# Input transfers regrouped, drain reordered with a late division, and one PSUM read split, in an attention-pooling kernel

## The edit

- The constants come in four transfers in place of two: first (three layer 1 weight blocks and the queries of octets 0 and 1), second (the fourth block, the biases and all queries), third (layer 2 weights), rest (layer 3 weights and mask constants), with the keys of octets 0, 1 and 2 between them. The bias matmuls move behind the heads of octet 0, and VectorE makes w_query between its weights for octets 0 and 1.
- ScalarE reads the first half of the layer 2 banks, pairs 0 and 2, in two operations with a semaphore step each. pool_keys waits for each of the two banks by itself.
- In the drain octet 28 is shared out to four separate banks ahead of layer 3 of octet 30 and pooled before the last masked scores. Octets 30 and 31 are shared out from the exponentials, not yet divided by their total; the inverse totals are spread by eight small matmuls, and one VectorE operation multiplies the last two octets at the end. Two idle matmuls of 400 columns stand in place of one of 512. The shares of octet 31 wait for the pooling of octet 29, where they waited for that of octet 30.

```diff
             sp.dma_start(w[:], first).then_inc(first_in, 16)
             load_keys(0)
+            sp.dma_start(q[:], second).then_inc(second_in, 16)
             load_keys(1)
+            sp.dma_start(w2[:], third).then_inc(third_in, 16)
+            load_keys(2)
             sp.dma_start(c[:], rest).then_inc(rest_in, 16)
-            load_keys(2)
...
-            biases()
             for step in range(OCTETS):
                 layer1_heads(step)
+                if step == 0:
+                    biases()
...
             def layer2_heads(g):
...
                 wait(pe, pool_ready, shared_by(g))
-                wait(pe, h2_ready, 2 * g - 1)
+                if shared_by(g) == 0:
+                    wait(pe, h2_ready, 3 * g - 1)
...
             layer2_tails(LAST)
-            layer3(LAST - 1)
             pe.wait_ge(pool_ready, LAST_MIXED + 2)
             share_out(LAST_MIXED + 2)
+            pe.wait_ge(logits_free, 1)
+            layer3(LAST - 1)
             layer3(LAST)
             share_out(LAST_MIXED + 3)
             pe.wait_ge(pool_ready, LAST_MIXED + 3)
-            nc.tensor.matmul(head_ps[:, 0], idle[:, 0:128], idle[:], start=True, stop=True)
+            for n in range(2):
+                nc.tensor.matmul(tail_ps[:, 0:LATE_WARM], idle[:, 0:128], idle[:, 0:LATE_WARM], start=True, stop=True)
             share_out(LAST - 1)
-            pe.wait_ge(pool_ready, LAST)
+            pe.wait_ge(pool_ready, LAST - 1)
+            inverses_out()
             share_out(LAST)
...
+            def inverses_out():
+                pe.wait_ge(inv_ready, GROUPS)
+                for p in range(PAIRS):
+                    rows = slice(QUAD * p, QUAD * (p + 1))
+                    for o in range(MOST):
+                        nc.tensor.matmul(bank_of(p)[:, T + o:T + o + 1], share[rows, o].rearrange("j s e -> j (s e)"),
+                                         inv_total[rows, 0:1], start=True, stop=True, skip_group_check=True)
...
+            def layer2_out(g):
...
+                for p in (0, 2):
+                    nc.scalar.activation(h2[:, g % H2_SLOTS, p], bank_of(p)[:, 0:T],
+                                         ACT.Relu, bias=b2_col).then_inc(h2_ready, 1)
+                if g < LAST:
                     wait(act, pool_half, shared_by(g + 1))
                 slot = h2[:, g % H2_SLOTS].rearrange("p (r c) t -> p r c t", r=2)
-                nc.scalar.activation(slot[:, :, col], pair_ps[:, 2 * col:2 * col + 2, 0:T],
-                                     ACT.Relu, bias=b2_col).then_inc(h2_ready, 1)
+                nc.scalar.activation(slot[:, :, 1], pair_ps[:, 2:4, 0:T], ACT.Relu, bias=b2_col).then_inc(h2_ready, 1)
...
-                    if p == 0 and g <= LAST_MIXED:
-                        dve.wait_ge(h2_ready, 2 * (g + SHARE_LAG - 1) + 1)
+                    if p in (0, 2) and g <= LAST_MIXED:
+                        dve.wait_ge(h2_ready, 3 * (g + SHARE_LAG - 1) + 1 + p // 2)
...
             pool_keys(LAST_MIXED + 1, (0, 2))
+            pool_keys(LAST_MIXED + 2, (3, 0, 1, 2))
             masked_scores(GROUPS - 1)
-            pool_keys(LAST_MIXED + 2, (1, 3, 0, 2))
+            pool_keys(LAST_MIXED + 3, (0, 1), done=False)
             inverse(GROUPS - 1)
-            pool_keys(LAST_MIXED + 3, (1, 3, 0, 2))
-            pool_keys(LAST_MIXED + 4, (1, 3, 0, 2))
-            pool_keys(LAST_MIXED + 5, (1, 3, 0, 2))
+            pool_keys(LAST_MIXED + 3, (2, 3))
+            pool_keys(LAST - 1, range(PAIRS))
+            pool_keys(LAST, range(PAIRS))
+            dve.wait_ge(pool_ready, OCTETS)
+            last_two = pooled[:, LAST - 1:OCTETS].rearrange("p o (r c) -> p c r o", r=2)
+            inverses = pair_ps[:, :, T:T + MOST].rearrange("p (c r) o -> p c r o", c=2)
+            nc.vector.tensor_tensor(last_two, last_two, inverses, ALU.mult).then_inc(divided, 1)
```

More of the change, by code:

```diff
@@ L29 @@
 WARM_UPS = 2
+LATE_WARM = 400
 STORED_FIRST = 24
@@ L35 @@
 SHARED_AT = T
-W1_AT, BIAS_AT = 0, 4 * WCOLS
+W1_AT, EARLY_AT = 0, 3 * WCOLS
+FIRST = EARLY_AT + FIRST_OWN * PAIRS
+W1_Q_AT, BIAS_AT = 0, WCOLS
 QUERY_AT = BIAS_AT + 3
-FIRST = QUERY_AT + OCTETS * PAIRS
+SECOND = QUERY_AT + OCTETS * PAIRS
 W2_AT, W2T_AT = 0, H2_PAD
-W3_AT = W2T_AT + SIDES * H2_PAD
+THIRD = W2T_AT + SIDES * H2_PAD
+W3_AT = 0
 IOTA_AT = W3_AT + MOST * QUAD
@@ L44, with build @@
 REST = PICK_AT + MOST * SIDES
-def build(nc, keys_t, first, rest, lengths, pooled_out, query_out):
+def build(nc, keys_t, first, second, third, rest, lengths, pooled_out, query_out):
     ctx = ExitStack()
@@ L60, in build @@
         w = sbuf("w", [128, FIRST])
+        q = sbuf("q", [128, SECOND])
+        w2 = sbuf("w2", [128, THIRD])
         c = sbuf("c", [128, REST])
@@ L84, in build @@
         pooled = sbuf("pooled", [128, OCTETS, PAIRS])
[L86 to L90, removed]
+        w1_k, w1_diff, w1_prod = (w[:, W1_AT + n * WCOLS:W1_AT + (n + 1) * WCOLS] for n in range(3))
+        q_early = w[:, EARLY_AT:FIRST].rearrange("p (g n) -> p g n", g=FIRST_OWN)
+        w1_q = q[:, W1_Q_AT:BIAS_AT]
+        b1_head, b1_tail, b2_col = (q[:, BIAS_AT + n:BIAS_AT + n + 1] for n in range(3))
+        q_all = q[:, QUERY_AT:SECOND].rearrange("p (g n) -> p g n", g=OCTETS)
+        w2_head = w2[:, W2_AT:W2T_AT]
+        w2_tail = w2[:, W2T_AT:THIRD]
         w3 = c[:, W3_AT:IOTA_AT].rearrange("p (o j) -> p o j", o=MOST)
@@ L98, in build @@
         out_ps = psum("out_ps", [128, 512])
-        first_in, rest_in, lengths_in = (sem(n) for n in ("first_in", "rest_in", "lengths_in"))
+        first_in, second_in, third_in, rest_in, lengths_in = (
+            sem(n) for n in ("first_in", "second_in", "third_in", "rest_in", "lengths_in"))
         key_in = [sem(f"key_in{g}") for g in range(OCTETS)]
@@ L127, in build @@
         pool_ready = sem("pool_ready")
+        logits_free = sem("logits_free")
+        divided = sem("divided")
         pool_out = sem("pool_out")
@@ L156, in in_turns, with outside @@
         def in_turns(g):
-            return g in (LAST_MIXED + 1, LAST_MIXED + 2)
+            return g == LAST_MIXED + 1
+        def outside(g):
+            return g in (LAST_MIXED + 2, LAST - 1)
         def shared(g, p):
@@ L163, in shared @@
                 return head_ps[:, p // 2, T * (p % 2):T * (p % 2 + 1)]
-            if g == LAST - 1:
+            if outside(g):
                 return (head_ps[:, 0], head_ps[:, 1], tail_ps, out_ps)[p][:, 0:T]
@@ L186, in _ @@
             sp.dma_start(pooled_out[:, 0:STORED_FIRST], pooled[:, 0:STORED_FIRST]).then_inc(pool_out, 16)
-            sp.wait_ge(pool_ready, OCTETS)
+            sp.wait_ge(divided, 1)
             sp.dma_start(pooled_out[:, STORED_FIRST:OCTETS], pooled[:, STORED_FIRST:OCTETS]).then_inc(pool_out, 16)
@@ L194, in _ @@
             pool.wait_ge(first_in, 16)
+            pool.wait_ge(second_in, 16)
             pool.wait_ge(w1_ready, 1)
@@ L243, in biases @@
                 pe.wait_ge(w1_ready, 2)
-                pe.wait_ge(first_in, 16)
+                pe.wait_ge(second_in, 16)
                 for r in range(2):
@@ L250, in biases @@
                 for p in range(PAIRS):
-                    last = nc.tensor.matmul(tail_ps[QUAD * p:QUAD * (p + 1), 0:OCTETS], w_query[:, HEAD:WCOLS],
+                    last = nc.tensor.matmul(out_ps[QUAD * p:QUAD * (p + 1), 0:OCTETS], w_query[:, HEAD:WCOLS],
                                             q_all[:, :, p], start=True, stop=True)
@@ L274, in layer1_tails @@
             def layer1_tails(g):
-                if g == 0:
-                    pe.wait_ge(bias_ready, 2)
                 for p in range(PAIRS):
@@ L288, in layer2_heads @@
                 if g == 0:
-                    pe.wait_ge(rest_in, 16)
+                    pe.wait_ge(third_in, 16)
                     pe.wait_ge(bias_ready, 2)
                 wait(pe, pool_ready, shared_by(g))
-                wait(pe, h2_ready, 2 * g - 1)
+                if shared_by(g) == 0:
+                    wait(pe, h2_ready, 3 * g - 1)
                 for col in range(2):
                     if col == 1:
-                        wait(pe, h2_ready, 2 * g)
+                        wait(pe, h2_ready, 3 * g)
                     for s in range(SIDES):
@@ L313, in layer3 @@
                 if g >= LAST - 1:
-                    pe.wait_ge(h2_ready, 2 * g + 2)
+                    pe.wait_ge(h2_ready, 3 * g + 3)
+                if g == 0:
+                    pe.wait_ge(rest_in, 16)
                 if o == 0:
@@ L329, in share_out @@
                         pe.wait_ge(prob_ready, k + 1)
-                    else:
-                        pe.wait_ge(prob_act, k - GROUPS + 3)
+                    elif k == GROUPS - 2:
+                        pe.wait_ge(prob_act, 1)
+                    else:
+                        pe.wait_ge(exp_ready, GROUPS)
+                spread = expo if k == GROUPS - 1 else prob[:, k % 2]
                 for p in (0, 2, 1, 3) if in_turns(g) else range(PAIRS):
```

(94 more changed lines are left out.)

## What the kernel has to compute

```
q = broadcast_to(query[:, None, :], keys.shape)
din_all = concatenate([q, keys, q - keys, q * keys], axis=-1)      # 256 inputs
h = relu(din_all @ W1 + b1)                                        # 80 units
h = relu(h @ W2 + b2)                                              # 40 units
scores = transpose(h @ W3 + b3)
scores = where(arange(T) < seq_len, scores, -2.0 ** 32 + 1)
out = softmax(scores) @ keys
return concatenate([out, query], axis=-1)
```

## Where the time went without the edit

| | |
|---|---|
| time, median of 3 runs | 125.85 us (125.69 to 126.08) |
| profiled execution: its time, and the span of its slowest core | 126.01 us, 124.2 us |
| busy: PE, VectorE, ScalarE, GpSimd | 115.1, 86.8, 81.7, 70.5 us |
| PE busy from 12 to 108 us | 95.9 of 96.0 us |
| PE busy from 112 to 116, 116 to 120, 120 to 124.2 us | 2.4, 2.7, 1.1 us |
| granted clock of PE in those three stretches | 0.95, 0.50, 0.50 |
| transfers: w, c, keys of one octet | 257.5, 230.0, 400.0 KB |
| layer 2 read by ScalarE (128x400), tail read (128x200) | 594, 422 ns |

### Profiler output for the unedited kernel

One profiled execution on the slowest core, in us unless ns is written; L12 is line 12 of the kernel. 1 busy time (PEld: TensorE's weight loads), 2 busy tenths in 40 slices (PEclk: granted clock), 3 DMA queues, 4 the chain that ended last, 5 costly groups with the idle time before them and its releaser, 6 DMA issues.

```text
span 124.2 us, 5246 instructions; the slowest of 8 cores (121.5 to 124.2 us)
## 1 busy us (share of the span) xinstructions
PE 115.1 (93%) x2070; PEld 70.6 (57%) x2070; DVE 86.8 (70%) x409; ACT 81.7 (66%) x198; POOL 70.5 (57%) x82
## 2 busy tenths in 40 slices
PE   5969999999999999999999999999999999997750
PEld 2246656666666666666666666666666666653220
DVE  1722346787878888888888888888887878784533
ACT  4046768786868686868787786868686868673100
POOL 0099999999999988677685858585840000000000
PEclk9999999999999999999999999999999999999655
DMA  3899985444444433443343444444500000000000
GB/s 88 193 260 308 295 320 161 132 140 128 137 131 124 144 117 73 119 155 118 123 133 125 133 135 137 135 137 132 157 1 5 0 21 3 5 0 0 0 0 5
DMA packets 5495, 14.07 MB, mean 113 GB/s; under 512 B 992, under 2 KB 1248, under 8 KB 5472
## 3 DMA queue, kind: packets, MB, share of 16 engines
q1 hardware_dynamic: 5472, 13.75, 37.6%
HBM read 13.61 MB, written 0.13 MB: 111 GB/s over the span
## 4 chain that ended last, share of the span: by engine, by line
PE 88%; DMA 5%; DVE 3%; issue 1%; SPq 1%; DVEq 0%
PE head_ps L268 21%; PE pair_ps L299 19%; PE pair_ps L307 14%; PE out_ps L318 12%; PE tail_ps L278 9%; PE pair_ps L336 8%; DMA keys<-keys_t 5%; PE head_ps L336 3%; DVE product L498 2%; PE head_ps L364 2%; DVE out_ps L472 0%; SPq L173 0%; SPq L175 0%; DVE pooled L498 0%; DVE neg_top L476 0%
## 5 line engine op out<-in xcount | busy, mean ns | idle before, releaser
L399 ACT ACTIVATE h<-pair_ps,w 128x400 f32<-128x400 f32 x64 | 37.5, 594 | 21.9 <-PE pair_ps L307 20.4
L498 DVE CUSTOM_DVE_ANT_0 product<-pair_ps,keys 128x200 f32<-128x200 f32 x116 | 37.7, 364 | 17.2 <-PE pair_ps L336 16.8
L205 POOL TENSOR_TENSOR w_own<-w_scaled,w_key 128x384 f32<-128x384 f32 x30 | 30.2, 1006 | 13.6 <-PE tail_ps L278 12.4
L268 PE MATMUL head_ps<-keys,w_own 64*64 64x200 f32 x496 | 28.7, 342 | 0.5 <-DMA keys<-keys_t 0.4
L299 PE MATMUL pair_ps<-h,c 64*64 64x200 f32 x512 | 28.7, 337 | 0.1
L200 POOL TENSOR_TENSOR w_scaled<-w 128x384 f32<-128x384 f32 x30 | 24.9, 830 | 6.9 <-DVE w_own L450 5.7
L461 DVE TENSOR_SCALAR h<-head_ps,head_bias 128x200 f32<-128x200 f32 x62 | 23.3, 417 | 6.6 <-PE head_ps L268 6.6
L378 ACT ACTIVATE h<-head_ps,head_bias 128x200 f32<-128x200 f32 x62 | 23.1, 424 | 3.3 <-PE head_ps L268 2.1
L268 PEld LDWEIGHTS head_ps<-keys,w_own 64*64 64x64 f32 x496 | 16.2, 132 | 11.8 <-issue 7.7
L299 PEld LDWEIGHTS pair_ps<-h,c 64*64 64x64 f32 x512 | 17.0, 132 | 6.1 <-DVE pooled L498 4.3
L307 PE MATMUL pair_ps<-tails,c 32*128 32x200 f32 x256 | 19.9, 380 | 0.0
(11 more groups left out here) (44 smaller groups left out, 58.9 us busy)
## 6 DMA issues: line engine op xcount, KB each, us to landing
keys<-keys_t SPq DMA_DIRECT2D x32, 400.0 KB, 3.4
w<-first SPq DMA_DIRECT2D x1, 257.5 KB, 2.9
c<-rest SPq DMA_DIRECT2D x1, 230.0 KB, 7.2
query_out<-w SPq DMA_DIRECT2D x1, 64.0 KB, 4.4
pooled_out<-pooled SPq DMA_DIRECT2D x1, 48.0 KB, 1.5
len_i<-lengths SPq DMA_DIRECT2D x1, 8.0 KB, 8.2
pooled_out<-pooled SPq DMA_DIRECT2D x1, 16.0 KB, 1.4
```

What stands on the lines that cost most here:

```text
L205: nc.gpsimd.tensor_tensor(w_own[:, g % OWN_SLOTS], w_scaled[:], w_key[:, None, :].broadcast_to(shape), ALU.add).then_inc(own_step, 1)
L268: last = nc.tensor.matmul(head_banks(g)[HALF * r:HALF * (r + 1), s, T * col:T * (col + 1)], w_own[side, g % OWN_SLOTS, p, 0:HEAD], keys[si ...
L399: nc.scalar.activation(slot[:, :, col], pair_ps[:, 2 * col:2 * col + 2, 0:T], ACT.Relu, bias=b2_col).then_inc(h2_ready, 1)
L498: last = nc.vector.tensor_tensor_reduce(out=product[:, g % 2, p], in0=shared(g, p), in1=keys[:, g, p], scale=1.0, scalar=0.0, op0=ALU.mult ...
```

## Expected

The prediction took the end to be a PE and VectorE chain and the middle to be bound by PE. Drain minus 3.45, loop minus 0.4 and start minus 0.1 us took 125.85 to 121.9 us, range 120.9 to 123.9.

## On the chip

Change in run time: -3.0%.

| | before | after |
|---|---|---|
| time, median | 125.77 us (125.21 to 126.08) | 121.84 us (121.72 to 122.15) |
| ratio, 95% interval | | 0.970 (0.966 to 0.974) |
| profiled execution: its time, longest span | 126.01, 124.2 us (core 5) | 121.72, 119.9 us (core 1) |
| octet 5's heads start, slowest core | 20.8 us | 21.0 us |
| octet 31's heads start, slowest core | 105.4 us | 104.8 us |

The rows on octets 5 and 31 are starts in the timeline of each kernel's slowest core. Between these two cores the drain lost 3.7 us and the loop 0.9 us, while octet 5's heads came 0.3 us later. In the tables of the experiments the times, which are medians, and the ratios leave out the executions in a second, slower state, while two recorded expectations further down quote differences of medians over all executions (1.9 us for the drain alone, 0.8 us for the split read alone).

What follows compares the result with a forecast made beforehand.

Steps and rivals of the forecast that it cites:

- The clock in the drain, forecast at 2.2 us per core: Drain: PE no longer falls to half clock after its idle time before the last shares; counted as 2.2 us saved.
- a core with a full clock whose span was 2.7 us shorter: Drain, kernel before: core 2, mean clock 0.992 and not 0.965, cited in support of the 2.2 us.
- two idle matmuls straight behind the last logits and share_out(29): Drain: the new order puts them there, so the clock was expected to hold, for the 2.2 us.
- Octet 28 pooled in VectorE's idle time (minus 1.2 us): Drain: pool_keys(28), 1.2 us, moves into VectorE's 2.15 us of idle time before the last masked scores; minus 1.2 us.
- the last shares run beside the pooling of octet 30 (minus 0.8 us): Drain: the last shares stop waiting for pool_keys(30), closing VectorE's gap before the last pooling; minus 0.8 us.
- the late division (plus 0.3 us): Drain: the division was expected to add about 0.3 us.
- The last logits wait for the bank, forecast at plus 0.45 us: Drain: the last logits wait for logits_free, counted as a cost of 0.45 us.
- the forecast said 3.45 us: Drain: the sum of its forecast gains and costs, minus 3.45 us.
- The loop, forecast at minus 0.4 us: Loop, 26 steps: freeing the first bank after one 200-column read ends pooling 0.1 us earlier; minus 0.4 us in all.
- most of it hidden under PE: Loop: most of the 0.1 us earlier pooling end was expected not to show; only minus 0.4 us counted in all.
- The start, forecast at minus 0.1 us: Start: second octet's heads wait for keys until 8.57 us; bytes ahead hardly change, earlier weights offset by later biases; minus 0.1 us.
- The way to the other side that was named: PE starts first heads at half clock, drain's clock still falls, late biases delay steps: 126.5 us; chance of slower 0.04.

## Looking back

### Why the prediction was right, and where it was not

The main cause of the measured outcome, 125.77 to 121.84 us, is the new drain, and in it the new order of work. With the drain put back as it was and all else changed, the kernel took 124.76 us, so it carries 2.9 of the 3.9 us; with only its two idle matmuls left out, the kernel took 122.16 us, no clear difference. The order, the four banks for octet 28 and the late division were never run apart. The split read carries about 0.9 us, and the regrouped start nothing that was measured: with the old start and the rest of the change the kernel took 121.88 us, with overlapping intervals. Run alone, the new drain gave the longest span 3.1 us less, but the time only 2.2 us less; the difference lies outside the spans and stays open.

- **The clock in the drain, forecast at 2.2 us per core.** Right in size for the old order and the worst core. With only the idle matmul moved ahead of PE's idle time (three of 400 columns for one of 512), the granted clock stayed at 1.00 through the last shares and the drain of the slowest core went from 18.8 to 16.6 us. Some 0.4 us of that is the matmul's place and not the clock. The forecast also leaned on a core with a full clock whose span was 2.7 us shorter: 0.9 us of that was an earlier start, and its drain was 1.8 us shorter (17.0 us). PE's idle time, read as 1.63 us (113.96 to 115.59 us), is 1.56 us by the profile.
- **What holds it in the new order: "two idle matmuls straight behind the last logits and share_out(29)".** This step failed. With the two left out, six of eight cores kept the full clock through their last shares and had a drain of 14.7 to 14.8 us against 15.1 us. The order itself shortens PE's idle time ahead of the shares of octet 30 to 1.1 us, where it was idle for 1.6 us before; that this is what keeps the clock up is likely, not shown. The two cores whose clock still fell had drains of 15.2 and 15.1 us, up to 0.5 us longer and not 2.2 us, since little work was left. That is no more than with the idle matmuls, so these saved nothing.
- **Octet 28 pooled in VectorE's idle time (minus 1.2 us), the last shares run beside the pooling of octet 30 (minus 0.8 us), the late division (plus 0.3 us).** All three are there. The pooling of octet 30 starts 2.64 us after the masked scores and not 5.16 us, and the last pooling follows after another 1.15 us and not 2.40 us, both with the clock's part included; the gap ahead of the last pooling is gone; the end grew by 0.19 us.
- **The last logits wait for the bank, forecast at plus 0.45 us.** Mis-sized. PE did wait 0.50 us, but the masked scores start 0.1 us earlier than before, counted from octet 31's heads. The shares of octet 28 go to four banks at once and take 0.6 us, where they took 1.28 us in two turns: enough to pay for the wait.
- **From one core to the slowest of eight.** The drain lost 3.7 us from slowest core to slowest core, where the forecast said 3.45 us, and only 1.8 us on the two cores whose clock had held before (17.0 to 15.2 us). The time lost 2.9 us. Before, the slowest core was one whose clock had fallen in the drain (124.2 us), and a core with a later start but a held clock was at 122.9 us. Once all drains are alike, the slowest core is the one with the slowest start.
- **The loop, forecast at minus 0.4 us with "most of it hidden under PE".** This term was mis-sized, by a factor of two. The step went from 3.255 to 3.221 us, 0.89 us in 26 steps, and it did so on every core of each kernel that had the split read; the split read alone took the kernel to 124.42 us. The direction was right: pooling, and with it PE's weight load, came 0.1 us earlier in the step. But PE being busy all the time did not mean that it lost nothing: its layer 2 group took 0.71 us on the chain before, and 0.68 us with the earlier weights. The same edit dropped a wait of PE, which no run separates; the weight load follows the end of the pooling by 0.06 us with and without it.
- **The start, forecast at minus 0.1 us.** No gain or loss was measured. The way to the other side that was named, heads that start at half clock, seems to have happened on the slowest core: they took 1.61 and 1.51 us in place of 0.91 us each, and that core ended a microsecond behind the rest. But it happened with the old start too, with 0.91 and 1.61 us on the slowest core. Among the cores of one profile the latest start of octet 5's heads was 20.4 to 21.2 us in five kernels with the old start and 21.0 to 22.7 us in three with the new one, so a small loss by the new start is not excluded.

The total, 121.9 us forecast and 121.84 us measured, is so close because two misses cancel: the drain gave some 0.5 us less than forecast in the time, and the loop 0.5 us more. That closeness is luck.

### What to carry to other kernels

Where the metric is the slowest of several cores, subtract a gain from each core and take the maximum again, since the core that becomes slowest is another one. Before adding idle matmuls to hold the clock, check whether a reordering already closes the gap, and what work is left behind it to be slowed. A wait of 0.17 us on a weight load can go with 0.03 us lost in every step on an engine that the profile shows as fully busy: compare the pieces of the chain of waits with those of a stretch that has no such wait.

### What the runs showed of the hardware

- The first matmuls can be slow for a time that differs from core to core in the same execution. After the change, octet 1's heads took 0.91 us on seven cores and 1.51 us on the eighth. The record of the granted clock shows 1.00 in that stretch all the same, so there the durations have to be read. The Trainium skill, "TensorE: Matmul & The Clock Gate", section "What's actually happening", says that the number of slow matmuls at the start of one kernel varies from run to run; here it also varies between the cores of one run.
- The clock can rise and fall again within the first 10 us. In the kernel with the old start and the rest of the change, on the slowest core, two idle matmuls of 512 columns took 2.07 us, as at half clock in the old drain (1.12 us at full clock). Octet 0's heads, for which PE had waited 1.67 us, then took 0.91 us, and octet 1's took 1.61 us, with a granted clock of 0.50 from 8 us on.
- In the drain of the kernel before, 1.6 us of idle time on PE were followed by the half clock on six of eight cores; on the other two, after the same idle time, it stayed at 1.00 through the last shares. With 1.1 us of idle time, in the new drain without its idle matmuls, it stayed up through the last shares on six of eight.
